# Message stage of a graph network: four transfers of Q rows per step are begun by ScalarE instead of SyncE

**Trace summary.** The page is one execution under the profiler, slowest core; times in us unless marked ns, Lnnn a source line. Parts: engine busy times, 40 slices in busy tenths (PEclk is TensorE's granted clock), DMA queues, the critical chain, the costliest instruction groups (busy, mean ns, idle before and its releaser), DMA issues. The chain is left out here.

```text
span 2894.0 us, 51972 instructions
## 1 busy us (share of the span) xinstructions
PE 1990.9 (69%) x15441; PEld 1606.3 (56%) x15442; DVE 1395.5 (48%) x2559; ACT 780.0 (27%) x1318; POOL 1011.5 (35%) x1142
## 2 busy tenths in 40 slices
PE   1777677778999999678546565646556555655489
PEld 0333344458999999545345455535445454554477
DVE  7857766655444444555534343424334333433642
ACT  1686466541111111111212122212212221222110
POOL 3211221122000000000076776766767667664000
PEclk9989998778999999889756565655656655556789
DMA  4211111110000000700122222222222222222100
GB/s 140 83 49 37 54 53 53 67 61 1 2 2 2 2 2 23 280 1 4 35 51 52 46 50 49 49 48 47 50 48 49 49 49 46 49 48 31 58 2 17
DMA packets 86636, 132.96 MB, mean 46 GB/s; under 512 B 48616, under 2 KB 55656, under 8 KB 86462
## 3 DMA queue, kind: packets, MB, share of 16 engines
q1 hardware_dynamic: 59214, 88.38, 9.5%
q0 software_dynamic: 25344, 38.98, 6.7%
q10 hardware_dynamic: 1904, 3.21, 0.4%
HBM read 95.89 MB, written 34.58 MB: 45 GB/s over the span
## 5 line engine op out<-in xcount | busy, mean ns | idle before, releaser
L1341 POOL DMA_INDIRECT counts<-p_rows,rows x784 | 836.8, 1067 | 353.7 <-issue 258.4
L1510 PE MATMUL ps_e_z<-e_w_q,counts 128*128 128x96 f32 x1584 | 316.4, 383 | 348.2 <-ACT counts L1468 225.1
L929 PE MATMUL ps_hop<-y,counts 128*128 128x192 f16 x6250 | 525.7, 247 | 24.6 <-DVEq L816 12.1
L929 PEld LDWEIGHTS ps_hop<-y,counts 128*128 128x128 f16 x6250 | 520.2, 98 | 30.0 <-DVEq L816 12.1
L1510 PEld LDWEIGHTS ps_e_z<-e_w_q,counts 128*128 128x128 f32 x1584 | 302.5, 293 | 378.5 <-ACT counts L1468 236.4
L1521 PE MATMUL ps_e_seg<-counts 128*128 128x96 f32 x1584 | 314.1, 363 | 164.7 <-issue 133.9
L1521 PEld LDWEIGHTS ps_e_seg<-counts 128*128 128x128 f32 x1584 | 285.6, 270 | 215.6 <-issue 213.0
L559 DVE TENSOR_TENSOR hot_w<-iota_w,places_now 128x1600 f16<-128x1600 f16 x300 | 297.2, 991 | 181.2 <-PE ps_counts L585 169.8
L585 PE MATMUL ps_counts<-hot_w,hot_p 128*128 x1196 | 294.9, 379 | 128.7 <-DVE hot_p L559 80.3
L1468 ACT ACTIVATE counts<-ps_e_u 96x1024 f32<-96x1024 f32 x99 | 101.0, 1020 | 825.8 <-remote 542.2
L526 POOL TENSOR_TENSOR places_now<-places,origins (+1 forms) x302 | 116.9, 387 | 452.2 <-DVE hot_p L559 280.5
(11 more groups left out here) (343 smaller groups left out, 2161.7 us busy)
## 6 DMA issues: line engine op xcount, KB each, us to landing
counts<-count_rows SPq DMA_DIRECT2D x30, 800.0 KB, 6.8
count_rows<-attr_split SPq DMA_DIRECT2D x25, 800.0 KB, 3.8
counts<-p_rows,rows POOLq DMA_INDIRECT x784
e_attr<-attr_parts SPq DMA_DIRECT2D x99, 72.0 KB
attr_parts<-attr_split SPq DMA_DIRECT2D x9, 784.0 KB, 16.3
attr<-attr_parts SPq DMA_DIRECT2D x50, 140.6 KB
e_dst_rows<-dst_row SPq DMA_DIRECT2D x99, 64.0 KB
e_w_q<-q_rows SPq DMA_DIRECT2D x396, 12.0 KB
```

Source lines behind the costliest of these rows:

```text
L929: mm = pe.matmul(ps[:, r, 0:2 * D], k.counts[:, m, b, :], y[:, odd, b, :], start=b == 0, stop=b == NB - 1)
L1341: nc.gpsimd.indirect_dma_start(z[:, slot, j, :], None, k.p_rows, bass.IndirectOffsetOnAxis(rows, 0)) \
L1510: mm = pe.matmul(ps_z[:, two, j // (STEP_TILES // 2), at:at + D], u_hot[:, two, j * P:(j + 1) * P], w_q[:, fed, j // Q_TILES, :], start=Tr ...
```

**Old kernel.**

- median of 3 runs: 2900.73 us (2899.9 to 2903.26)
- profiled execution: 2895.72 us, span 2894.0 us
- message stage in the trace: about 1450 to 2660 us
- PE, DVE, ACT busy there (1210 us): 693.52, 466.93, 261.79 us
- POOL busy there: 840.84 us
- VectorE, mean of one (us): L1367, L1375, L1382, L1388, 2 x L1399: 1.22, 1.22, 0.96, 0.96, 2 x 0.31
- ScalarE, mean of the Square, L1477: 0.84 us

**Computes.**

```python
def _mlp(h, W, b, gamma, beta):
    h = relu(h @ W + b)
    mu = mean(h, axis=0); var = mean(square(h - mu), axis=0)
    return gamma * (h - mu) * rsqrt(var + EPS) + beta
node_feat = _mlp(x, W_node, ...)
edge_feat = _mlp(edge_attr, W_edge, ...)          # (100000, 4) @ (4, 96)
message = concatenate([x[src], x[dst], edge_feat], axis=1)
message = _mlp(message, W_msg, ...)               # (100000, 288) @ (288, 96)
agg = segment_sum(message, dst, num_segments=3125)
return agg + node_feat
```

**Change tried.** SyncE keeps the two transfers with fixed addresses and passes no first nodes in the 98 steps; the loop of rest visits is as before. ScalarE loads the four first nodes with one load, begins the four transfers of the first three steps ahead of everything else, and those of step s + 3 behind the edge activation of step s + 2. That activation already waits until the product of step s, which had the buffer, is done.

```diff
@@ -1268,6 +1268,14 @@
     return tuple(eng.value_load(k.rest_tab[c:c + 1, bass.ds(n, 1)], min_val=0, max_val=top) for c, top in enumerate(tops))
 
 
+def span_lows(nc, k, engine, s):
+
+    _, lows = nc.values_load_multi_w_load_instructions(
+        k.lows[0:1, s, 0:Q_SPANS], [engine], min_val=0, max_val=NP - Q_WIDE,
+        skip_runtime_bounds_check_because="the setup clamps every span's first node to 0 and NP - Q_WIDE")
+    return lows
+
+
 def pass_messages(nc, k):
 
 
@@ -1321,11 +1329,10 @@
 
             sp.wait_ge(pool_made, 1)
             for s in range(STEPS):
-                lows = [sp.value_load(k.lows[0:1, s, n:n + 1], min_val=0, max_val=NP - Q_WIDE) for n in range(Q_SPANS)]
                 if s >= FED:
 
                     sp.wait_ge(z_done, s - FED + 1)
-                feed(s % FED, s, lows)
+                feed(s % FED, s, [])
 
             with sp.Fori(0, rest_steps(sp, k)) as n:
                 s, span, more, before = rest_entry(sp, k, n)
@@ -1468,6 +1475,10 @@
                 nc.scalar.activation(u_hot[0:D, two, :].rearrange("p (h e) -> p h e", h=2), ps_u[:, :, :], ACT.Relu) \
                     .then_inc(u_ready, 1)
 
+            def feed_rows(s):
+                for n, low in enumerate(span_lows(nc, k, mybir.EngineType.Activation, s)):
+                    act.dma_start(w_q[D:P, s % FED, n, :], k.q_rows[bass.ds(low, Q_WIDE), :]).then_inc(fed_in[s % FED], 16)
+
             def rectified(s, slot):
                 act.wait_ge(z_added, s + 1)
                 nc.scalar.activation(z[:, slot, :, :], z[:, slot, :, :], ACT.Relu).then_inc(z_relu, 1)
@@ -1476,12 +1487,17 @@
                 act.wait_ge(sq_added, s + 1)
                 nc.scalar.activation(z_sq[:, :, :], z[:, slot, :, :], ACT.Square).then_inc(squared, 1)
 
+            for s in range(FED):
+                feed_rows(s)
             edge_mlp(0, 0)
             edge_mlp(1, 1)
             for s in range(STEPS):
                 rectified(s, s % SLOTS)
                 if s + 2 < STEPS:
                     edge_mlp(s + 2, s % 2)
+
+                if s + FED < STEPS:
+                    feed_rows(s + FED)
 
             with act.Fori(0, rest_visits(act, k)) as x:
                 edge_mlp(x + STEPS, 0)
```

**Predicted.** The prediction took GpSimd to bound the message stage, at 1091 of about 1200 us. To 2901 us it added 17 us for later feeds in 34 bursts, giving 2918 us, range 2865 to 2970.

**Outcome.** The kernel needs nearly the same time, 0.4% less.

The changed kernel takes 2892.66 us against 2904.03 us, medians of 20 runs each: ratio 0.996, interval 0.9948 to 0.9972. It is faster by about 11 us. The prediction was 2918 us, slower by 17.

What follows compares the result with a forecast made beforehand.

Steps and rivals of the forecast that it cites:

- GpSimd sets the pace: Message stage: GpSimd's gathers and issue take 1091 of about 1200 us; a change elsewhere gains at most about 95 us.
- SyncE is near its limit in bursts, so its relief brings little: Message stage: SyncE's feed cycle took 5.64 us, but VectorE needs about 5.0 us a step too, so little is won.
- disturbed bursts: Message stage: 34 times when other engines catch up, counted from SyncE's 34 semaphore waits, 203.4 us in all over 98 steps.
- ScalarE's load and issues: ScalarE's step: load about 1 us, four issues 1.92 us calm, up to 11.20 us disturbed; step about 5.6 us when calm.
- The worst case of 14.9 us: ScalarE's step in the message stage at its longest, with 11.20 us of issues, above GpSimd's 11.1 us a step.
- The feed lands 2 to 4 us later ... about +17 us: Q rows start after ScalarE's edge activation, delaying TensorE's edge product; some 0.5 us in each of 34 bursts reaches GpSimd's slots.
- The other side, late Q rows: If late Q rows slow the message stage's bursts, SyncE's relief returns about a third of 91.7 us: 2870 us; no separate chance.

**Why the prediction was wrong: the number of instructions counted, not the moved issues.**

- **GpSimd sets the pace: right.** Its 784 gathers took 836.8 us before and 836.9 after, and the gain between the first and the last (1190.2 us before, 1182.1 after) is idle time: of its waits of over 1 us for a slot, one of the four buffers that the gathers fill, 32 became 29.
- **SyncE is near its limit in bursts, so its relief brings little: the premise failed.** Its six issues were complete 10.0 us (median) ahead of the edge product, the one that makes a step's edge features and waits for them. The 34 waits that the prediction took for disturbed bursts are times when SyncE was early. What its relief did bring came by the number of instructions, which the prediction left out (below).
- **ScalarE's load and issues: nearly right.** The load was estimated at 1 us and took 0.91 us (median); four issues took 1.76 us (median) where 1.92 was said. The worst case of 14.9 us did not come, as its 11.20 us of issues were read from a stretch in which many of SyncE's instructions, short ones too, took 0.70 or 1.40 us each. On ScalarE four issues took at most 3.25 us.
- **"The feed lands 2 to 4 us later ... about +17 us": this step failed.** The 0.5 us that each of 34 bursts was to pass on to GpSimd came from no row. The Q rows do come later: the margin to the edge product fell from 10.0 to 2.8 us. But from 1470 to 2640 us TensorE stood only 9.4 us before these products after the change, 3.6 us of it for Q rows, and GpSimd's idle time fell by 8.3 us. The delay was used up by slack. Two kernels with 51798 and 51800 instructions, one with the four transfers begun by SyncE and one by ScalarE, took 2948.79 and 2943.78 us: the move cost nothing (intervals overlap). Both, as the kernels named below, have bounds on the register loads of an earlier stage, which by themselves cost some 50 us.
- **The other side, late Q rows, had the right sign and the wrong cause.** Before the change TensorE stood 2.0 us in all ahead of the edge products of that stretch, 1.9 us of it waiting for nothing that the profile shows. With the transfers left on SyncE and only its four checked loads per step replaced by one bare load, the kernel was 9.1 us faster than its counterpart (intervals overlap). A gain of 4 to 5 us by the move itself is neither shown nor excluded.
- **What the sum left out is the main cause: the number of instructions.** The changed kernel has 1076 fewer (50896 for 51972), by the loads' register operations and assertions on an engine whose time was taken to be free. The strongest evidence is two kernels timed on one chip. One is the changed kernel with 2352 semaphore increments added to SyncE, which load nothing; SyncE's transfers still came at least 6.7 us ahead of their use. The other is the kernel before without the 784 register operations and assertions, with loads and transfers as before. The second has 2060 fewer instructions and took 13.8 us less (2931.8 for 2945.6 us, no run of one within the range of the other). Each against its own counterpart, timed on another chip, the increments made the kernel 0.61% slower and the missing operations made it 0.38% faster; four unused checked loads per step put back cost 10.1 us. Of these three only the first has intervals apart, and just so. All have the sign of the count. Per 1000 instructions they come to 6 to 14 us, and the change, with 1076 fewer, measured 11 us.
- **How the count costs time is read from the traces, and argued.** GpSimd's waits for slots come some 37 us apart (32 in 1190.2 us). Ahead of them, in the trace before, SyncE and in part TensorE go on by one start or end of an instruction per 0.70 us, while GpSimd's gathers keep their pace. TensorE's sums then finish late: in one such stretch VectorE went on 16.09 us after its last work, and GpSimd, out of slots, stood 6.71 us.
- **What stays open** is why these stretches come. A higher clock isn't the gain: the granted clock of TensorE was 0.757 to 0.774 in the 20 runs of the changed kernel, and 0.768 to 0.779 in seven of the kernel before. Instruction loading goes with the count too: between the first and the last gather one instruction queue carried 42 transfers before and 34 after, 52 with the increments and 36 without the checks, and no run tells it from the rest. Every execution here lists a granted clock and a span, so all seem to be recorded ones. The Trainium skill, "NOTIFIC — the notification-queue block", sections 7.1 and 10, says that the path for trace records always holds back its producers inside rather than lose a record, and can hold some 500 of them in flight. The count of instructions would matter by that rule, and these runs agree in direction; but no run here was without recording, so that it is the cause is not shown.

**What to carry to other kernels.**

Count the instructions of every engine, idle ones too: register loads, their assertions and semaphore operations have no busy time in the profile, yet about 1000 of them on SyncE were worth some 10 us here. Before an engine is called late, measure the margin from its issue to the first use, in every step; a long issue on the timeline may be a stretch in which its engine crawls whatever it does. To tell two effects of one change apart, measure each with the other held: here the count with the transfers in place, and the transfers with the count in place. If waits of several engines end together and short instructions start at multiples of one interval, look for a common cause before pricing any of them.

**What was not expected of the hardware.**

In the slow stretches an 18 ns assertion on SyncE took 700 ns, and a 17 ns increment as much. Four issues and one bare load of four registers cost ScalarE little: 1.76 us and 0.91 us per step. Bounds on the register loads of the counting stage cost about 54 us for 904 instructions, far more per instruction than in the message stage; why is not shown.
